# Projecting two batches ahead and inverting in four groups on GpSimd, in a DeltaNet and expert layer

### Which function is being tuned?

```python
x = x + _L0_conv_ref(_ln_c(x), Wq, Wk, Wv, Wb, Wo)
t = _to_tokens(x)
t = t + _L0_ffn_ref(_ln_t(t), gate_w, gate_b, w_fc, b_fc, w_proj, b_proj)
...
q = l2norm(heads(jax.nn.silu(t @ Wq)))
k = l2norm(heads(jax.nn.silu(t @ Wk)))
v = heads(jax.nn.silu(t @ Wv))
beta = jax.nn.sigmoid(t @ Wb).transpose(0, 2, 1)
...
def step(S, inp):                       # a chunk of 16 tokens, 16 chunks in order
    kk = jnp.einsum('bhid,bhjd->bhij', ki, ki)
    T = eye + jnp.where(strict, bi[..., :, None] * kk, 0.0)
    rhs = bi[..., None] * (vi - jnp.einsum('bhcd,bhde->bhce', ki, S))
    U = jax.scipy.linalg.solve_triangular(T, rhs, lower=True)
    qk = jnp.einsum('bhid,bhjd->bhij', qi, ki)
    O = jnp.einsum('bhcd,bhde->bhce', qi, S) + jnp.einsum('bhij,bhje->bhie', jnp.where(incl, qk, 0.0), U)
    S_new = S + jnp.einsum('bhcd,bhce->bhde', ki, U)
    return (S_new, O)
```

### What does the change do?

The loops of the projection are written out, and every engine but the scheduler works on batch b + 2 while the scores of batch b are made (three buffers for keys, values and queries in place of two). The squares move from GpSimd to the scalar engine; the square root and the reciprocal become a fast inverse root in nine small vector operations. The normalised tokens of batches 2 to 7 and the residual also move to the scalar engine. Beta, and its spreading over the two images of a pair, moves to GpSimd, and a product with it replaces the mask of the key scores. The inverse takes four groups of four tiles with three heads a partition, column by column from the last back; 60 pairs of operations in place of 30, each on half the elements. Two groups are inverted in batches 3 to 7 of the projection, the other two in the first nine steps of the scan. The conversion of wo, and the clearing of a tile of zeros, move into the projection.

```diff
-QT, HS = 2, 2
+QT, HS = 4, 4
 LP = 128 // HS
-INVERSE = {4: (0, 4), 5: (4, 8), 6: (8, 12), 7: (12, 15)}
+INVERSE = {3: (0, 6), 4: (6, 11), 5: (11, 18), 6: (18, 24), 7: (24, 30)}
+LATER = {0: (30, 34), 1: (34, 37), 2: (37, 40), 3: (40, 44), 4: (44, 49), 5: (49, 51), 6: (51, 55), 7: (55, 57), 8: (57, 60)}
...
+SEED = 1597463007.0
+SEED2 = 1595932665.0
+KAPPA = 0.375 ** 0.2
+SLOPE, TOP = -0.703952009 * KAPPA, 1.68191391 * KAPPA
...
+        lanes_in = [half[:, first:last, :].rearrange("p e n -> p (e n)")[:, 0:4 * LH * CH * CH].bitcast(f32)
+                    .rearrange("p (q i h j) -> p q i h j", q=2, i=CH, h=LH)
+                    for half, first, last in ((pjh, 0, 3), (pjl, E - 3, E))]
+        lane_n, lane_m = ([a[:, q % 2, :, :, :] for q in range(QT) for a in ((first, last)[q // 2],)]
+                          for first, last in ((lanes_in[0], last_n), (lanes_in[1], last_m)))
...
-        def eliminate(eng, math, lane_n, lane_m, m, done, first):
-            rows, w = CH - 1 - m, m + 1
-            pr = prod[:, 0:rows * LH * w].rearrange("p (i h j) -> p i h j", i=rows, h=LH)
-            below = lane_m[:, 0:w, :, m + 1:CH].rearrange("p j h i -> p i h j")
-            if first + 2 * m > ONE:
-                eng.wait_ge(done, first + 2 * m)
+        def eliminate(math, eng, at):
+            q, k = at // (CH - 1), at % (CH - 1)
+            m = CH - 1 - k
+            n, x, w = lane_n[q], lane_m[q], CH - m
+            pr = prod[:, 0:m * LH * w].rearrange("p (j h i) -> p j h i", j=m, h=LH)
+            left = x[:, 0:m, :, m:CH]
+            if k:
+                eng.wait_ge(inverted[q], 2 * k)
+            else:
+                eng.wait_ge(ln_ld[q], 16 * HS)
+                if q:
+                    eng.wait_ge(inverted[q - 1], 2 * (CH - 1))
             math.tensor_tensor(
-                pr, lane_n[:, m + 1:CH, :, m].unsqueeze(3).broadcast_to([128, rows, LH, w]),
-                lane_m[:, 0:w, :, m].rearrange("p j h -> p h j").unsqueeze(1).broadcast_to([128, rows, LH, w]),
-                ALU.mult).then_inc(done, 1)
-            eng.wait_ge(done, first + 2 * m + 1)
-            math.tensor_tensor(below, below, pr, ALU.subtract).then_inc(done, 1)
+                pr, n[:, m, :, 0:m].rearrange("p h j -> p j h").unsqueeze(3).broadcast_to([128, m, LH, w]),
+                x[:, m, :, m:CH].unsqueeze(1).broadcast_to([128, m, LH, w]), ALU.mult).then_inc(inverted[q], 1)
+            eng.wait_ge(inverted[q], 2 * k + 1)
+            math.tensor_tensor(left, left, pr, ALU.subtract).then_inc(inverted[q], 1)
...
                     for b in range(B):
-                        if b + 1 == B:
-                            sp.wait_ge(s_inv, ONE + 2 * (CH - 1))
-                            for c in range(DEEP):
-                                load_inverse(sp, c)
-                        step(b, b % 2, b // 2, 2 if b + 2 < B else 1 if b + 1 < B else 0)
-                        if b == 3:
+                        store_scores(b, 0)
+                        if b in (2, 4, 6):
                             for j in range(2):
-                                sp.wait_ge(st_n[j], ONE + 16 * (b + 1))
-                            load_lanes(sp, lane_n, 0, ln_ld)
+                                sp.wait_ge(st_n[j], 16 * b)
+                            load_lanes(sp, b // 2 - 1)
+                        if b + 1 < B:
+                            store_kvq(b + 1)
                         if b == 5:
                             for c in range(DEEP):
                                 load_kv(sp, c)
                                 load_q(sp, c)
                                 load_p(sp, c)
...
-                    def squares(b, u):
-                        pool.wait_ge(kv_out, ONE + 2 * b + 2)
-                        pool.wait_ge(qb_out, ONE + 2 * b + 2)
-                        pool.wait_ge(ss_done, ONE + b)
-                        nc.gpsimd.tensor_tensor(sqw[u][:, :, 0:H, :], kvw[u][:, :, :, 0:D],
-                                                kvw[u][:, :, :, 0:D], ALU.mult).then_inc(sq_done, 1)
-                        nc.gpsimd.tensor_tensor(sqw[u][:, :, H:2 * H, :], qw[u][:, :, :, :],
-                                                qw[u][:, :, :, :], ALU.mult).then_inc(sq_done, 1)
...
+                    def betas(b):
+                        pool.wait_ge(qb_out, 2 * b + 2)
+                        for a in range(2):
+                            last = nc.gpsimd.tensor_scalar(bp[:, 2 * b:2 * b + 2, :, a], btan[b % 3][:, :, :], 1.0,
+                                                           half[:, a:a + 1], ALU.add, ALU.mult)
+                        last.then_inc(bp_done, 1)
+                    def dense_q(b):
+                        pool.wait_ge(kn_done, b + 1)
+                        nc.gpsimd.tensor_copy(qw[b % 3][:, :, :, :], qn[b % 2][:, :, :, 0:D]).then_inc(q_in, 1)
...
+                    for b in range(B):
+                        if b + 1 < B:
+                            betas(b + 1)
+                            dense_q(b + 1)
+                        if b == min(INVERSE):
+                            pool.wait_ge(pads, 2 + 2 * (CH + 1))
+                        for at in range(*INVERSE.get(b, (0, 0))):
+                            eliminate(nc.gpsimd, pool, at)
...
-                    def lengths(b, u):
-                        act.wait_ge(ss_done, ONE + b + 1)
-                        if not first_use(b):
-                            act.wait_ge(rn_done, ONE + b - 1)
-                        nc.scalar.activation(rnw[u][:, :, :], ssw[u][:, :, :], ACT.Sqrt, bias=eps_c[:, 0:1])\
-                            .then_inc(sn_done, 1)
...
+                    def squares(b):
+                        act.wait_ge(kv_out, 2 * b + 2)
+                        act.wait_ge(qb_out, 2 * b + 2)
+                        if b >= 2:
+                            act.wait_ge(ss_done, b - 1)
+                        nc.scalar.activation(sqw[b % 2][:, :, 0:H, :], kvw[b % 3][:, :, :, 0:D], ACT.Square)
+                        nc.scalar.activation(sqw[b % 2][:, :, H:2 * H, :], qw[b % 3][:, :, :, :], ACT.Square)\
+                            .then_inc(sq_done, 1)
...
+                    def tokens(b):
+                        act.wait_ge(s_drop, 1 if b < PARTS[1][0] // 2 else 2)
+                        act.wait_ge(tT_filled, b - 1)
+                        for t in range(2 * b, 2 * b + 2):
+                            last = nc.scalar.activation(tw[b % 2][:, t % 2, :], x_sb[:, t, :], ACT.Identity,
+                                                        bias=drop[:, t:t + 1], scale=rstd[:, t:t + 1])
+                        last.then_inc(t_ready, 1)
+                    def residual(lo, hi):
+                        act.wait_ge(s_grown, 1)
+                        for t in range(lo, hi):
+                            nc.scalar.activation(r_sb[:, t, :], x_sb[:, t, :], ACT.Identity,
+                                                 bias=drop[:, t:t + 1], scale=grown[:, t:t + 1])
+                    out_tT(0)
+                    out_tT(1)
+                    for j in range(2):
+                        out_kvq(0, j)
+                    squares(0)
+                    tokens(2)
+                    for j in range(2):
+                        out_kvq(1, j)
+                    squares(1)
+                    out_tT(2)
+                    tokens(3)
+                    for b in range(B):
+                        out_kqT(b, 0)
+                        if b + 2 < B:
+                            out_kvq(b + 2, 0)
+                        out_kqT(b, 1)
+                        if b + 3 < B:
+                            out_tT(b + 3)
+                        if b + 4 < B:
+                            tokens(b + 4)
+                        if b + 2 < B:
+                            out_kvq(b + 2, 1)
+                            squares(b + 2)
+                        if b == B - 2:
+                            act.wait_ge(s_wo, 16)
+                            nc.scalar.activation(woh[:, :, :], wo_sb[:, :, :], ACT.Copy, scale=WSCALE)
+                            nc.scalar.activation(wo_sb[:, :, :], wo_sb[:, :, :], ACT.Copy, scale=WSCALE)
+                        if b >= B - 3:
+                            residual(*((0, 4), (4, 10), (10, NT))[b - B + 3])
...
+                    def inverse_lengths(b):
+                        u, i32 = b % 2, mybir.dt.int32
+                        x, y = (w[u][:, :, :].rearrange("p t h -> p (t h)") for w in (ssw, rnw))
+                        a, r = near[0][:, :], near[1][:, :]
+                        if b >= 2:
+                            dve.wait_ge(kn_done, b - 1)
+                        chain(nc.vector.tensor_scalar(x, x, 1e-6, None, ALU.add))
+                        chain(nc.vector.tensor_scalar(a.bitcast(i32), x.bitcast(i32), -0.5, SEED2, ALU.mult, ALU.add))
+                        chain(nc.vector.tensor_tensor(r, a, a, ALU.mult))
```

(160 more changed lines are left out.)

442 lines of the change are left out of this document (193 added, 249 removed).

### Where does the old version spend its time?

How to read it: one execution, slowest core, us unless ns; L and a number is a source line. 1 busy time by engine, 2 the same in 40 slices (tenths; PEclk the granted TensorE clock), 3 DMA queues, 4 the chain that set the end, 5 groups by cost and what they waited for, 6 DMA issues and landing times. The chain is left out here.

```text
span 473.9 us, 19838 instructions
## 1 busy us (share of the span) xinstructions
PE 353.7 (75%) x8080; PEld 284.2 (60%) x8080; DVE 282.4 (60%) x627; ACT 190.3 (40%) x436; POOL 251.6 (53%) x309
## 2 busy tenths in 40 slices
PE   0568878786368789999983650289999999999960
PEld 0346555554246667777762540269988988888850
DVE  2636576688504447777765579634766666566450
ACT  3446575544222547777754540123231322322300
POOL 1342222789499963555550530434877766778351
PEclk9958797855555769999985555569999999999995
DMA  5013224325596227888740240331455565556431
GB/s 206 10 50 106 100 100 150 117 101 174 122 240 204 75 76 231 251 247 244 218 153 1 71 169 33 96 106 19 97 140 127 120 153 140 115 118 178 88 36 16
DMA packets 45544, 59.20 MB, mean 125 GB/s; under 512 B 13567, under 2 KB 39709, under 8 KB 45231
## 3 DMA queue, kind: packets, MB, share of 16 engines
q1 hardware_dynamic: 34609, 36.61, 24.3%
q0 software_dynamic: 10288, 20.06, 19.2%
q10 hardware_dynamic: 592, 1.77, 1.2%
HBM read 30.05 MB, written 16.45 MB: 98 GB/s over the span
## 5 line engine op out<-in xcount | busy, mean ns | idle before, releaser
L1689 POOL DMA_INDIRECT out<-yo,give x39 | 65.2, 1673 | 46.7 <-DMA out<-yo,give 24.9
L1549 PE MATMUL ps<-xs,w_up 128*128 128x256 f16 x384 | 57.9, 280 | 2.4 <-ACT hw L1619 1.7
L1673 POOL DMA_INDIRECT row<-d_x,take x39 | 39.7, 1019 | 36.1 <-POOLq L1236 24.5
L1608 ACT ACTIVATE xb<-xs 64x256 f16<-64x256 f16 (+1 forms) x23 | 8.8, 384 | 105.7 <-DVE xs L1630 105.7
L1549 PEld LDWEIGHTS ps<-xs,w_up 128*128 x384 | 37.7, 99 | 12.0 <-issue 4.0
L1658 DVE TENSOR_TENSOR hl<-hw,hh 128x512 f16<-128x512 f32 (+1 forms) x69 | 42.7, 619 | 2.4
L804 POOL TENSOR_SCALAR kx<-kvt,cst 128x192 f32<-128x192 f32 x32 | 29.2, 922 | 17.5 <-PE ps L1105 13.2
L1666 DVE TENSOR_SCALAR yo<-ps,slot_gate 128x192 f32<-128x192 f32 x39 | 14.8, 414 | 38.8 <-PE ps L1573 37.9
L1619 ACT ACTIVATE hw<-ps 128x512 f32<-128x512 f32 (+1 forms) x69 | 31.3, 514 | 6.0 <-PE ps L1549 6.0
L632 PE MATMUL ps<-wqh,tTh 96*128 96x384 f16 (+1 forms) x64 | 25.6, 399 | 9.1 <-DVE tTl L534 6.9
L1573 PE MATMUL ps<-pjh,hh 128*128 x192 | 31.8, 248 | 0.2
(11 more groups left out here) (251 smaller groups left out, 974.9 us busy)
## 6 DMA issues: line engine op xcount, KB each, us to landing
own_up<-w_up SPq DMA_DIRECT2D x28, 192.0 KB
pjs<-wproj POOLq DMA_DIRECT2D x7, 576.0 KB, 7.2
d_kv<-kvw SPq DMA_DIRECT2D x8, 384.0 KB, 2.5
d_pt<-w_up SPq DMA_DIRECT2D x16, 192.0 KB, 2.7
kvt<-d_kv SPq DMA_DIRECT2D x16, 192.0 KB, 4.0
pt<-d_pt SPq DMA_DIRECT2D x16, 192.0 KB, 3.0
x_sb<-wfc POOLq DMA_DIRECT2D x8, 384.0 KB, 5.7
fcs<-wfc POOLq DMA_DIRECT2D x6, 384.0 KB, 4.6
```

The lines of the kernel that those rows point to most:

```text
L1549: last = nc.tensor.matmul(ps[:, NP * u + m // 2, (m % 2) * n:(m % 2 + 1) * n], w[k][:, m * 128:(m + 1) * 128], x, start=(k == 0), stop=(k ...
L1673: nc.gpsimd.indirect_dma_start(row[s % RB][:, half, :], None, d_x.rearrange("p t c -> (p t) c"), bass.IndirectOffsetOnAxis(ap=take[:, at:a ...
L1689: nc.gpsimd.indirect_dma_start(out, bass.IndirectOffsetOnAxis(ap=give[:, at:at + 1], axis=0), yo[s % YB][:, half, :], None, compute_op=ALU ...
```

### What were the times without the change?

| | |
|---|---|
| time, median of 3 runs (lowest, highest) | 476.08 us (469.41, 477.55) |
| the profiled execution, its span | 475.64 us, 473.9 us |
| first and last work of the projection on the vector engine (after the input) | 7.57 us, 123.4 us |
| from one sum of squares to the next in the projection | 10.5 us (58.91 to 69.37), 13.2 us (80.85 to 94.09) |
| first subtraction of the scan, second | 133.64 us, 146.25 us |
| TensorE busy, 0 to 475 us | 353.7 us (75%) |
| VectorE, ScalarE, GpSimd busy | 282.4, 190.3, 251.6 us |
| granted TensorE clock, mean | 0.809 |

### Faster or slower?

New time over old: 0.9684, so faster.

The changed kernel takes 459.55 us (median of 4 runs, 457.33 to 466.60) against 474.67 us of the kernel before (4 runs, 469.41 to 477.55): ratio 0.9684, 95% interval 0.9641 to 0.9726. The forecast was 446 us with 432 to 462 as range. The profiled execution took 460.54 us, its span is 458.8 us; before they were 475.64 and 473.9 us. The highest of the four times is from a disturbed execution at a lower granted clock (0.804 against 0.816 to 0.829), which the ratio leaves out.

What follows compares the result with a forecast made beforehand. The prediction took the projection to be held by the vector engine's waits for squares and the first scan steps by GpSimd's eliminations. Gains of 14 + 9 + 7 = 30 us gave 476 - 30 = 446 us, range 432 to 462.

Steps and rivals of the forecast that it cites:

- The prediction's first point: Projection: the vector engine waits 31.2 us for GpSimd's squares, the chain being one batch deep; two batches ahead removes most.
- The term of the projection, 14 us: Projection, about 15 to 124 us: two batches ahead, with squares on the scalar engine, gains 14 us.
- The longer prologue: Start of the projection: an added cost of projecting two batches ahead; with the small chains 5 us in the adverse case.
- The term of 9 us for the first scan steps: First four scan steps: held by GpSimd's 7.5 us a step, they come near about 6 us, gaining 9 us.
- The term of 7 us for the third tile's inverse: Scan: the vector engine's 7.84 us wait for this inverse, behind the large lane load, goes; 7 us gained.
- The strongest way to the other side: GpSimd's eliminations slow the vector engine, projection gains nothing, prologue and chains cost 5 us, later scan steps wait: about 478 us.

### Why was the prediction right in direction and too high in size?

**The main cause of the gain is that the projection runs two batches ahead.** The prediction's first point was that the vector engine waits in each batch for the squares, 31.2 us in all, since the chain from projecting a batch to its keys and queries was one batch deep. That holds. From the first scores to the second last ones the kernel before took 82.1 us, the changed kernel 61.8 us, and the changed kernel put back to one batch ahead, with all else left changed, 82.3 us. So in that stretch all else that was changed gives nothing together at a depth of one; the gain is that of the depth, with the interleaving of two batches that comes with it. The sum of squares waits 0.0 us in the changed kernel, and batches without eliminations take 7.5 to 7.9 us against 10.3 to 12.3 us.

The prediction left out what then sets the pace. From 30 to 60 us TensorE is busy 29.37 us in the changed kernel. Its granted clock is 0.91 there, against 0.77 before and 0.80 with one batch ahead. So the shorter batches are fewer waits and a higher granted clock together; how much is clock was not separated.

With one batch ahead restored the whole kernel took 483.89 us, 1.0242 of the kernel before; the changed kernel takes 0.9684 of it. By these the depth is worth 1.0242 / 0.9684 - 1 = 5.8% of the changed kernel's time (4.9 to 6.7% by the two intervals), about 26 us; the two profiled spans differ by 20.6 us. Either is more than the whole gain of 15 us. The rest of the change, at a depth of one, costs about 2.4%. In the projection's batches it costs nothing (82.3 against 82.1 us), though it adds nine small vector operations, about 2 us a batch. The cost comes later. The last scores wait 7.22 us for a store that stands behind eight loads, and the eliminations end at 127.5 us in place of 119.9. The scan starts 3.8 us later than in the kernel before and takes 116.8 us in place of 111.6, and the stages behind give 3.5 us back.

Moving the squares was the minor part: alone in the old kernel it gave 0.4% (0.9960), with 1.0 inside the interval, and undone alone in the new one it cost about 1.6%.

**The term of the projection, 14 us, was about right.** The last scores came 14.7 us sooner and the scan's first subtraction 15.8 us sooner. That the sum is so near is in part luck, for two parts that it did not name lie inside. By the second last scores 20.7 us had been gained. About 6 us of it went again in a new wait: SyncE issues eight loads of inverses in 6.01 us ahead of a store, and the last scores wait 7.0 us for that store. The loads are eight because four groups need four loads a tile in place of two, and they are in front because the change moved them there; in the kernel before four loads came behind that store. With the store put first and half of the loads on the scalar engine's queue, the last scores came 4.6 us sooner, the scan began 4.0 us sooner and the kernel took 455.54 us. The longer prologue that the prediction named did not show: the first scores come at 36.33 us against 36.66.

**The term of 9 us for the first scan steps failed at its reason.** The prediction said that these steps are held by GpSimd, from its being busy 22.8 of 25 us and from 7.5 us of its work a step. With all eliminations of the scan left out the old kernel took 473.99 us, ratio 1.0012, and its fifth subtraction came at 176.64 us against 176.83. The eliminations had kept GpSimd busy beside the path, not on it. What those steps show is TensorE: a granted clock of 0.50 from 130 to 150 us, the 1.2 GHz level of its two levels of 1.2 and 2.4 GHz, with the engine busy 7 to 8 of each 10 us before the clock rises to 0.69, and waits for its own instructions of 3.12 us at 141.68 and 1.66 us at 162.83. That clock and those waits together pace the steps is what the rows suggest; neither was changed in a run. With four groups the first five subtractions take 40.7 us in place of 43.2, a gain of 2.5 us and not 9.

**The term of 7 us for the third tile's inverse failed.** The prediction put the vector engine's 7.84 us of waiting down to the large lane load in front. With half of that load it waits 8.23 us; without eliminations 9.0 us, and with two groups in the new projection 10.4 us. Half the bytes did not free the queue: SyncE issues the lane load as four transfers in 2.72 us in place of two in 1.29 us. In every one of these kernels the loads of the first experts' weights run at the same time: the DMA engines' share was 1.02 from 130 to 140 us in the old kernel. That these weights are the cause was not tried, so the cause of this wait stays open.

**The scan then lost what it had won.** The eleven later steps take 74.5 us against 68.4. The views of waits show what is new in them, first in the kernel after, 158 to 234 us, then in the kernel before, 177 to 246 us (engine and line, what it waited for, us in all, times, longest):

```profile
ACT w_up L1045 <- DMA pjs<-wproj: 6.4, 2, 3.5
...
PE ps L1152 <- ACT qT L1020: 3.3, 2, 1.9
PE ps L1128 <- issue: 2.9, 2, 2.7
```

```profile
POOL kx L804 <- DMA kvt<-d_kv: 4.0, 1, 4.0
...
PE ps L1072 <- ACT wT L976: 1.7, 10, 0.2
...
PE ps L1126 <- issue: 0.2, 1, 0.2
```

The scalar engine now waits 6.4 us for expert weights, TensorE waits 3.3 us for the scalar engine behind them, and 2.9 us for its own instructions. With two groups the same steps take 70.8 us and the scalar engine waits 3.1 us. So 3.7 of the 6.1 us lost come with the four groups; that these waits carry it is read from the views and was not tried, and the other 2.4 us stay open. Regrouping the inverse is nearly neutral in all: 458.21 us with two groups, ratio 0.9682, against 0.9684 with four.

**The sum.** 14 + 9 + 7 = 30 us was forecast. The terms measured 15.8, 2.5 and 0 us, and the later scan steps gave back 6.1. The stages behind the scan are together 2.9 us shorter (2.3 up to the experts and 0.6 in them). Of the 2.3 us 2.0 are a shorter wait for the first rows that the experts gather (1.48 us against 3.48). No run tied that to the change, and the old kernel without eliminations, with the same code there, was itself 2.1 us shorter in these stages. 15.8 + 2.5 - 6.1 + 2.9 = 15.1 us, the difference of the spans. The prediction had the direction and its first term right; the time lies in the range of 432 to 462 us only because the range allowed for half the gain.

**The strongest way to the other side did not come, but two of its parts are there.** It had GpSimd slowing the vector engine and small chains that cost more than they give. Beside eliminations the small chained operations stretch from 0.21 to 0.58 us, and the first two batches with eliminations take 10.7 and 11.0 us in place of 7.7. Only the first of them can be put down to GpSimd in this way: the granted clock is 0.98 there and TensorE is busy 8.39 of 10.71 us. In the second the granted clock is 0.55 and TensorE is busy all 11.02 us. And the eleven later scan steps do take 6.1 us longer. But the chains, together with all else that was changed, leave the batches as long as they were even at a depth of one (82.3 against 82.1 us up to the second last scores).

### What carries over to other kernels?

When one engine waits in each round for another's small result, look first at how many rounds ahead the chain starts. One more batch in flight took a wait of 31.2 us to nothing and the batches from 82.1 to 61.8 us, where a faster producer alone moved the waits elsewhere and gave 0.4% of the time. A share of busy time does not make an engine the limit: leave its work out once, before building on it. Splitting work into more groups also multiplies its transfers; look at what stands behind them in the queue that issues them in order, for a store on which the next buffer depends can be held back (7.0 us here).

### What did the runs show that was not expected?

The same small vector operation, two inputs of 128x48 in SBUF, took 0.21 us alone and 0.58 us while GpSimd eliminated; the vector engine's timeline of the kernel after, two instances of one line:

```profile
58.17 0.21 DVE L571 TENSOR_TENSOR near<-near 128x48 f32<-128x48 f32 x1
...
68.14 0.58 DVE L571 TENSOR_TENSOR near<-near 128x48 f32<-128x48 f32 x1
```

The Trainium skill, "GPSIMD Engine Reference", section "Specifications", says that GpSimd shares its SBUF interfaces with the vector engine, with contention for vector operations of two SBUF inputs; the trace agrees, 0.58 against 0.21 us. GpSimd's operations stretch too: two spreads in the scan took 1.51 us at 120.97, where the vector engine had nothing to do, and 4.42 us at 153.97, where it ran one operation after another until 158.4. The mean of one spread rose from 922 ns to 1148 ns. That the vector engine is the reason is read from the overlap and was not tried.
